# A two-layer graph attention kernel: loads two slots on, x_mid reads one slot on, and a reordered tail

## The diff under test

- The xt loads of graphs 10 and 11 move from slots 6 and 7 to the ends of slots 8 and 9. The x and adj loads of graphs 8 to 11 move from slots 6 to 9 to slots 8 to 11.
- The read of x_mid from DRAM for an item of layer 1 may start six slots ahead of it, not seven; where the blocks come later than that, nothing moves.
- TensorE turns item 59 between the two halves of S and V of item 60, not ahead of them. Its high half is made by ScalarE after the first half of the values of item 60, its low half by VectorE after the second masking of item 60.
- ScalarE normalises items 58 and 59 in slot 62 after hc_hi of item 63 and pt_hi of item 61, not ahead of them.
- The low half of the last item's values is made in two halves, around the low half of the first half of its pt.

```diff
+    def xt_load_slot(b):
+        return b + 2 if b in (6, 7) else POS[0, b]
+    def x_load_slot(b):
+        return POS[0, b] + (4 if b in (4, 5, 6, 7) else 2)
+    def freed_by(slot_of, k):
+        return [item(POS[0, b]) for b in range(B - 4) if slot_of(b) == k]
...
     def mid_read(k):
-        return [it for it in at(lambda j: max(block_slot(j), POS[1, ORDER[j][1]] - 7), k) if it.layer == 0]
+        return [it for it in at(lambda j: max(block_slot(j), POS[1, ORDER[j][1]] - 6), k) if it.layer == 0]
...
 # SyncE
             def slot(k):
-                it, old = item(k), item(k - 2)
-                if k > 1 and it.layer == 0 and ORDER[k][1] + 4 < B:
-                    load_next_xt(it)
-                if old is not None and old.layer == 0 and ORDER[k - 2][1] + 4 < B:
+                it = item(k)
+                if k > 1 and k not in (8, 9):
+                    for old in freed_by(xt_load_slot, k):
+                        load_next_xt(old)
+                for old in freed_by(x_load_slot, k):
                     wait_items(sp, x_bias_done, old)
                     load(x_in[old.b4], x_rows[old.b + 4], x_loaded[old.b4])
                     sp.wait_ge(mask_done, old.b + 1)
...
+                if k in (8, 9):
+                    for old in freed_by(xt_load_slot, k):
+                        load_next_xt(old)
...
 # TensorE, in scores_and_values, after each half c
                     last.then_inc(sv_psum[c], 1)
+                    if k == EXTRA + 1 and c == 0:
+                        turn(item(EXTRA))
...
                 for old in turned(k):
-                    if (k == old.n + 2 or old.n == EXTRA) and not by_blocks(old):
+                    if k == old.n + 2 and not by_blocks(old):
                         turn(old)
...
-            pe.wait_ge(v_lo_done, ITEMS)
+            pe.wait_ge(v_lo_done, ITEMS + 1)
...
 # ScalarE
                 for old in turned(k):
-                    if (k == old.n + 2 or old.n == EXTRA) and not by_blocks(old):
+                    if k == old.n + 2 and not by_blocks(old):
                         high_half_of_pt(old)
                 for old in normal_early(k):
-                    normalise(old)
+                    if old.n < EXTRA - 1:
+                        normalise(old)
...
                     if k == old.n + 1 and old.n != EXTRA:
                         high_half_of_pt(old)
+                for old in normal_early(k):
+                    if old.n >= EXTRA - 1:
+                        normalise(old)
...
                     last = nc.scalar.activation(v_hi[it.n3][:, c, :], ps_sv[it.n2][:, c, 1, :], ACT.Copy)
+                    if k == EXTRA + 1 and c == 0:
+                        high_half_of_pt(item(EXTRA))
+                    if k == LAST and c == 0:
+                        last.then_inc(v_hi_done, 1)
...
 # VectorE
+            def low_half_of_v(it, c):
+                dve.wait_ge(v_hi_done, ITEMS + c)
+                nc.vector.tensor_tensor(v_lo[it.n3][:, c, :], ps_sv[it.n2][:, c, 1, :],
+                                        v_hi[it.n3][:, c, :].bitcast(F32), ALU.subtract).then_inc(v_lo_done, 1)
...
                 for old in turned(k):
-                    if (k == old.n + 2 or old.n == EXTRA) and not by_blocks(old):
+                    if k == old.n + 2 and not by_blocks(old):
                         low_half_of_pt(old)
...
                 mask_scores(it, 1)
+                if k == EXTRA + 1:
+                    low_half_of_pt(item(EXTRA))
                 for old in summed(k):
                     centre(old, old.n)
                 if k == LAST:
+                    low_half_of_v(it, 0)
                     low_half_of_last(0)
+                    low_half_of_v(it, 1)
...
-                low_half(it, v_hi_done, v_lo[it.n3][:], ps_sv[it.n2][:, :, 1, :], v_hi[it.n3][:], v_lo_done)
+                if k < LAST:
+                    low_half(it, v_hi_done, v_lo[it.n3][:], ps_sv[it.n2][:, :, 1, :], v_hi[it.n3][:], v_lo_done)
```

## What the kernel has to compute

```python
Q, K, V = x @ Wq, x @ Wk, x @ Wv
sc = jnp.einsum('bld,bmd->blm', Q, K) * scale
sc = jnp.where(adj == 0, -jnp.inf, sc)        # rows with no neighbour at all: 0.0
w = jax.nn.softmax(sc, axis=-1)
out = jnp.einsum('blm,bmd->bld', w, V)
y = x + out @ Wo + bo
x = (y - mean(y)) * rsqrt(var(y) + EPS) * gamma + beta
```

## Where the time went without the edit

| | value |
|---|---|
| time, median of 3 runs | 404.59 us (404.56 to 405.04) |
| profiled execution: its own time, its span | 405.08 us, 403.3 us |
| TensorE (PE) busy | 386.6 us, 96% of the span |
| VectorE (DVE) busy | 342.1 us, 85% |
| ScalarE (ACT) busy | 318.4 us, 79% |
| GpSimd (POOL) busy | 320.1 us, 79% |
| PE busy from 60 to 80 us, 80 to 100 us | 16.96 us, 18.64 us |
| PE busy from 100 to 350 us, in four stretches | 20.00 of 20, 30.00 of 30, 49.80, 50.00, 50.00 and 49.70 of 50 |
| PE busy from 385 to 404 us | 9.41 us |

### One profiled run, no edit

How to read it: one execution, slowest core, us unless ns; L and a number is a source line. 1 busy time by engine, 2 the same in 40 slices (tenths; PEclk the granted TensorE clock), 3 DMA queues, 4 the chain that set the end, 5 groups by cost and what they waited for, 6 DMA issues and landing times. The chain is left out here.

```text
span 403.3 us, 8346 instructions
## 1 busy us (share of the span) xinstructions
PE 386.6 (96%) x2206; PEld 337.9 (84%) x2206; DVE 342.1 (85%) x1229; ACT 318.4 (79%) x963; POOL 320.1 (79%) x286
## 2 busy tenths in 40 slices
PE   7999999698999999999999999999999999999982
PEld 7999998587888888888888888888888888887971
DVE  1578999498998979999898988989898988979897
ACT  3476887578898887879888887888888787868783
POOL 1556677688899888989989898988989888967852
PEclk9999999999999999999999999999999999999998
DMA  8990445556565646555656655566576343422122
GB/s 258 324 299 9 156 132 159 182 158 218 183 199 171 197 152 204 165 181 191 187 179 208 180 187 143 186 195 197 169 210 183 106 143 108 141 80 80 54 79 79
DMA packets 78975, 66.88 MB, mean 166 GB/s; under 512 B 6864, under 2 KB 71632, under 8 KB 78928
## 3 DMA queue, kind: packets, MB, share of 16 engines
q1 hardware_dynamic: 78928, 66.35, 52.4%
HBM read 42.99 MB, written 23.33 MB: 164 GB/s over the span
## 5 line engine op out<-in xcount | busy, mean ns | idle before, releaser
L791 ACT ACTIVATE prob<-ps_sv,neg_max 128x256 f32<-128x256 f32 x128 | 60.7, 474 | 53.0 <-DVE neg_max L902 53.0
L599 PE MATMUL ps_sv<-hc_hi,xt_lo 128*128 128x512 f32 x252 | 98.8, 392 | 0.0
L599 PE MATMUL ps_sv<-hc_lo,xt_hi 128*128 128x512 f32 x252 | 98.1, 389 | 0.0
L599 PE MATMUL ps_sv<-hc_hi,xt_hi 128*128 128x512 f32 x252 | 98.1, 389 | 0.0
L1103 POOL TENSOR_TENSOR rstd<-var_eps,minus_half 128x2 f32<-128x2 f32 x64 | 45.1, 704 | 32.3 <-DVE var_eps L868 32.0
L902 DVE CUSTOM_DVE_ANT_0 ps_sv<-ps_sv,mask 128x256 f32<-128x256 f32 x128 | 54.4, 426 | 18.2 <-PE ps_sv L599 17.6
L1059 POOL TENSOR_TENSOR xt_lo<-xt_in,xt_hi 128x512 fp32r<-128x512 f32 x31 | 40.4, 1304 | 23.1 <-ACT xt_hi L716 23.1
L754 ACT ACTIVATE normal<-centred,rstd 128x256 f32<-128x256 f32 x124 | 56.4, 510 | 2.0 <-issue 2.0
L599 PEld LDWEIGHTS ps_sv<-hc_hi,xt_lo 128*128 128x128 f32 x252 | 47.4, 188 | 10.0 <-DVE hc_lo L851 0.2
L599 PEld LDWEIGHTS ps_sv<-hc_hi,xt_hi 128*128 128x128 f32 x252 | 47.3, 188 | 10.0
L599 PEld LDWEIGHTS ps_sv<-hc_lo,xt_hi 128*128 128x128 f32 x252 | 47.4, 188 | 9.5
(11 more groups left out here) (165 smaller groups left out, 1126.4 us busy)
## 6 DMA issues: line engine op xcount, KB each, us to landing
xt_in<-in_x_t_dram SPq DMA_DIRECT2D x32, 256.0 KB, 3.1
adj_in<-in_adj_dram SPq DMA_DIRECT2D x32, 256.0 KB, 4.5
x_in<-in_x_dram SPq DMA_DIRECT2D x32, 256.0 KB, 4.3
bounce<-blocks SPq DMA_DIRECT2D x32, 256.0 KB, 3.0
xt_mid<-bounce SPq DMA_DIRECT2D x128, 64.0 KB, 2.1
out_dram<-x_out SPq DMA_DIRECT2D x30, 256.0 KB, 2.5
p_bounce<-p_blocks SPq DMA_DIRECT2D x25, 256.0 KB, 2.1
w_WvT<-p_bounce SPq DMA_DIRECT2D x52, 64.0 KB, 2.0
```

The lines of the kernel that those rows point to most:

```text
L599: last = nc.tensor.matmul(ps_sv[it.n2][:, c, :, :], u[:, f, rows], h_and_c(w, k, f), start=(i == 0), stop=(i == len(terms) - 1))
L791: last = nc.scalar.activation(prob[it.n2][:, c, :], ps_sv[it.n2][:, c, 0, :], ACT.Exp, scale=-1.0, bias=neg_max[it.n2][:, c:c + 1], accum_ ...
```

## On the chip

The kernel now needs 1.2% less time.

The changed kernel takes 399.97 us (median of 4 runs, 399.27 to 400.51) against 404.57 us, a ratio of 0.9883 with a 95% interval of 0.9864 to 0.9901: 4.6 us faster. The profiled execution took 399.27 us, the fastest of the four, with a span of 397.5 us; that of the kernel before took 405.08 us, above all four of its timed runs (404.51 to 405.04), with 403.3 us. So the two spans differ by 5.8 us, 1.2 us more than the medians, and the traces have to be read with that in mind.

What follows compares the result with a forecast made beforehand. TensorE was taken to bound the kernel, hardly idling from 100 to 350 us, so only its few waits could give time. 404.6 - 3.6 (start of layer 1) - 0.3 (normals), turn at zero, gave 400.7 us, range 399.5 to 402.5.

Steps and rivals of the forecast that it cites:

- the first two waits: Start of layer 1: x_mid read leaves near 62 us, item 8's probabilities near 66, 4 us earlier, exceeding the 2.6 us wait.
- that term: Start of layer 1, around 60 to 95 us: 3.6 of 4.4 us of TensorE waits credited as gained.
- The 0.8 us held back: Start of layer 1: 3.6 of 4.4 us taken, since graph 10's delayed xt load lands about when ScalarE wants it.
- clears the way: SyncE's queue, start of layer 1: loads for graphs 8 to 11 two slots on let read and probability write leave earlier.
- the strongest way to lose: Layer 1 loads stall ScalarE and GpSimd, losing every mid gain; late turn costs 1 us: 405.6 us; slower 0.03.
- The later turn of item 59: Tail: removes 0.8 us prob wait, but TensorE could use the low half near 373.8, before 373.44; zero or slightly worse.
- the wait for prob: Tail: TensorE's 0.8 us wait, to be removed by moving item 59's turn, with no net gain credited.
- Normalising items 58 and 59 later: Tail: takes a GpSimd add away from beside the 3.74 us centring; 0.3 of the 1.0 us pt_lo wait credited.
- The three terms: Start of layer 1 3.6 us, item 59's turn zero or slightly worse, later normals in the tail 0.3 us.

## Looking back

### Why the prediction came out right, and which steps were wrong

The forecast was 400.7 us, within 399.5 to 402.5; the kernel takes 399.97. The main cause of the 4.6 us is the start of layer 1: between S and V of slots 9 and 13 TensorE needs 24.93 us, not 29.67. It stopped waiting for transposed probabilities (pt) and an x_mid that travel through DRAM, because SyncE's one queue issues them earlier. A kernel with only the loads and the two x_mid reads of graphs 4 and 5 moved reproduces these 24.93 us and takes 401.09 us where the kernel before takes 405.69.

- **The mechanism of the first two waits held.** TensorE's waits for the x_mid of graph 3 (0.7 us) and for the pt of item 8 (2.6 us) were to go because the read of that x_mid left near 62 us, not 67.17, and item 8's probabilities near 66, not 69.96. They left at 61.86 and 65.88, and both waits are gone.
- **The size of that term was too small.** 3.6 us was credited for three waits of 4.4 us (the two above and one for the pt of item 10), 4.74 us came. The 0.8 us held back, for the late xt load of graph 10, cost TensorE nothing: ScalarE did idle 1.42 us for it, but the pt_lo of item 8 was still ready in time. The stretch also gained 0.3 us beyond the three waits.
- **The step that failed is whom the term was credited to.** The prediction said that putting the loads two slots on "clears the way", counted all three waits under it and gave the later x_mid reads no part. With the loads moved alone the kernel took 406.22 us against 405.53: it gained 3.75 us up to slot 11 and lost 5.29 us by slot 13, because SyncE stood 4.3 us behind the bounce of graph 4 before that graph's read, with the xt of graph 11 and item 10's probabilities behind it. With the reads moved alone the kernel took 403.66 us against 405.53, and gained 0.44 us in that stretch. In both kernels the granted clock fell to 0.50 behind a long wait of TensorE, which an estimate from the traces puts at 1.6 us each; at full clock the loads alone would have gained about nothing there and the reads alone about 2.0 us. Together they gain 4.74, so the gain belongs to the pair: the loads clear slots 6 to 8, and the later read lets the delayed loads past in slots 9 and 10. What the prediction gave as the strongest way to lose, late loads stalling ScalarE until the gain is lost, is what happened with the loads alone: ScalarE idled 3.51 us for an xt load.
- **The later turn of item 59, put at zero or slightly worse, costs 0.5 us** in the traces: its high half waits for the first exponential of item 60, so TensorE reaches the average of item 59 6.56 us after the turn of item 58, not 6.06. With the turn put back alone it is 6.07 us. That the wait for prob vanished from the list of waits gained nothing.
- **Normalising items 58 and 59 later was credited 0.3 us; it is worth 0.9 us** in the traces. With that put back alone the stretch between the averages of items 59 and 61 grows from 12.40 to 13.43 us and TensorE waits 1.04 us for pt_lo again. The cause named in the prediction held, an add of GpSimd beside VectorE's centring: the four centrings fell from 3.74 to 2.71 us, and VectorE's work behind them ran without a gap, so nearly all of it reached TensorE.
- **That the total came so near is in part luck.** The three terms together were put at 3.9 us. In the traces they are 4.74, 0.93 and -0.50, 5.2 us in all: two were too small, and the loss by the turn hid part of that. The medians differ by 4.6 us.
- **What stays open** is the 0.89 us that the profiled execution gained between slots 13 and 59. Two other kernels with the same loads and reads changed by -0.1 us there, so it is more likely scatter between executions, and may be most of why the traces differ by 5.8 us and the medians by 4.6. The 0.7 us wait for xt_lo is also not safely the change's doing: it was absent from the kernel with only the tail changed, whose loads and reads are those of before. Nor are the two short waits for pt behind 110 us, 0.5 us together: two kernels with the loads and reads of the changed kernel have one of 0.3 or 0.4 us there. Whether the clock also fell in other executions of the kernels with the loads or the reads alone is not shown; one execution of each was profiled.

### What to carry to other kernels

In a queue that issues in program order, moving a transfer later is only half an edit: look at what it now stands in front of, and whether an issue that waits for another transfer to land (a write followed by its own read) holds everything behind it. Put the read of a bounce far enough behind its write that independent loads lie between them. And judge a removed wait by the stretch between two fixed instructions, not by the list of waits: here one wait of 0.8 us vanished and the stretch grew by 0.5 us. Such a stretch also shows what the list of waits can't: with the x_mid reads moved alone, matmuls ran at half the clock behind a wait of 3.00 us.

### What the runs showed of the hardware

VectorE's centring and GpSimd's adds slow each other when both read SBUF. The kernel before shows the adds beside four centrings, two centrings that begin ahead of an add, and two alone:

```profile
380.54 1.56 POOL L1097 TENSOR_TENSOR x_bias<-w_WqT,bo 128x512 f32<-128x512 f32 x1
382.05 1.47 POOL L1086 TENSOR_TENSOR x_out<-normal,beta 128x512 f32<-128x512 f32 x1
...
387.45 0.87 DVE L879 SCALAR_TENSOR_TENSOR centred<-y,neg_mean,gamma 128x256 f32<-128x256 f32 x2
387.93 1.54 POOL L1097 TENSOR_TENSOR x_bias<-w_WkT,bo 128x512 f32<-128x512 f32 x1
...
397.12 0.88 DVE L879 SCALAR_TENSOR_TENSOR centred<-y,neg_mean,gamma 128x256 f32<-128x256 f32 x2
```

Two centrings alone took 0.88 us (at 397.12 us, GpSimd idle), so an estimate for four alone is 1.76. They took 2.71 us beside one add and 3.74 us beside two, while the adds took 1.47 to 1.56 us, not the 1.27 to 1.30 us of adds elsewhere in the tail of the changed kernel. The pair at 387.45, already running when the add began, lost nothing, and the add took 1.54 us. The Trainium skill (SBUF — State Buffer, "Who interferes with whom") says that a VectorE instruction with two SBUF inputs contends with a GpSimd instruction that reads SBUF; the centring reads y and gamma from SBUF here, and this case's 2.71 and 3.74 us agree.

TensorE's granted clock fell to 0.50, from 2.4 to 1.2 GHz, for some 3.4 us in two of the traces: with the x_mid reads moved alone near 81 us, after TensorE had been idle for 3.00 us up to 80.04, and with the loads moved alone near 94 us, after waits of 0.83, 0.71 and 2.69 us, the last up to 93.32. In the kernel before it stayed at 1.00 behind 2.64 us of idle time up to 80.35. Four transpositions that take 0.60 us at the full clock took 1.05 us.

SyncE's wait for a bounce to land was longer where loads stood right in front of it in the queue: with the loads moved alone 4.7 us passed from the issue of graph 4's bounce, behind three loads, to that of its read, and in the changed kernel 2.0 us for graph 3's bounce, which had none right in front. The Trainium skill (DMA: Bandwidth & Descriptors, "Two DMAs through the same engine are not ordered") says that a transfer that reads what another wrote must be issued behind a wait for the first one's completion. Every read of a bounce here is issued that way, and no run leaves the wait out; what the runs moved is what stands behind it.
